# Decoder layer: the rounded high part of the squared relu written by DVE, the full square by ACT

## The diff under test

DVE's product now writes `hh`, in fp32r, in place of `hf`. ACT squares `rl` in float32 into `hf`, in place of copying `hf` to `hh`. The down product waits for DVE's product (`h`), the low parts wait for both. DVE's low part waits for all products that DVE has issued so far, and DVE's product for the down product of four chunks back. ACT's relu waits for its own square of two pieces back, because both use `rl`.

```diff
--- before.py
+++ after.py
@@ -203,7 +203,7 @@
         names = """pads ln_stat ln_mean ln_eps ln_pow y1 yT qc kvtok kvcp kvsq kvss kvms kvpow kvn kvtp kvnT v vv
             pq pk rq rk qadd kadd qtp ktp qT kT sc idm smx sub prb ptp pT pv rsum atn atp atT wo x1 y2 y2tp y2T
             pj rfqp rfq xo den drec x2 y3 y3tp y3T y3l cs rf rft ck kvs wh wl lg en one prbs topv topx topf dsum drc selc cmb
-            cmtp cT up rl h hh hlv hlp dn ot acc0 accp ftp base fin""".split()
+            cmtp cT up rl h hh hlv hlp dn ot acc0 accp ftp base fin hf""".split()
         S = {n: sem("s_" + n) for n in names}
 
         block = stack.enter_context(nc.Block())
@@ -508,7 +508,7 @@
                     pe.wait_ge(S["acc0"], 1) if e == 2 else pe.wait_ge(S["ot"], e - 2)
                 if c % PIECE == 0:
                     pe.wait_ge(S["wl"], NPC + c // PIECE + 1)
-                pe.wait_ge(S["hh"], n + 1)
+                pe.wait_ge(S["h"], n + 1)
                 bank = obank[e % 2][:, t]
 
                 last = j == CHUNKS - 1
@@ -673,14 +673,15 @@
                 act.wait_ge(S["up"], n + 1)
                 if n >= 2:
                     act.wait_ge(S["h"], n - 1)
+                    act.wait_ge(S["hf"], min(n - 1, nth(NSP)))
                 act.activation(rl[n % 2][:, t], ubank[c % UB][:, t], ACT.Relu).then_inc(S["rl"], 1)
 
-            def hidden_high(n):
+            def hidden_full(n):
                 c, t = piece(n), span(n)
-                act.wait_ge(S["h"], n + 1)
+                act.wait_ge(S["rl"], n + 1)
                 if c >= 4:
-                    act.wait_ge(S["dn"], c - 3)
-                act.activation(hh[:, c % 4, t], hf[:, c % 4, t], ACT.Copy).then_inc(S["hh"], 1)
+                    wait_low(act, nth(c - 4))
+                act.activation(hf[:, c % 4, t], rl[n % 2][:, t], ACT.Square).then_inc(S["hf"], 1)
 
 
             p = PAIRS - 1
@@ -690,12 +691,12 @@
             relu(0)
             relu(1)
             copy(y2T[:, :], X0[:, 0:128], "y2tp", p + 1, "y2T")
-            hidden_high(0)
+            hidden_full(0)
             query_exp(p)
             for n in range(2, AHEAD):
                 relu(n)
-                hidden_high(n - 1)
-            hidden_high(AHEAD - 1)
+                hidden_full(n - 1)
+            hidden_full(AHEAD - 1)
             y3_copies(p)
             relu(nth(0))
             act.wait_ge(S["lg"], 1)
@@ -704,7 +705,7 @@
             for c in range(1, NCH):
                 relu(nth(c))
                 if c - 1 < NSP:
-                    hidden_high(nth(c - 1))
+                    hidden_full(nth(c - 1))
                 if c in LATE_AT:
                     weights_high(2 * NPC - LATE + LATE_AT.index(c))
                 if c == 6:
@@ -760,7 +761,8 @@
                 c, t = piece(n), span(n)
                 if not on_pool(c):
                     return
-                pool.wait_ge(S["hh"], n + 1)
+                pool.wait_ge(S["h"], n + 1)
+                pool.wait_ge(S["hf"], n + 1)
                 if c >= 4:
                     pool.wait_ge(S["dn"], c - 3)
                 low(hl[:, c % 4, t], hf[:, c % 4, t], hh[:, c % 4, t], "hlp")
@@ -1035,16 +1037,17 @@
                                                 in1=tok(rl[n % 2][:, t]), op0=ALU.max, op1=ALU.mult), "h")
                     return
                 if c >= 4:
-                    v.wait_ge(S["hh"], nth(c - 4) + 1)
+                    v.wait_ge(S["dn"], c - 3)
                     wait_low(v, nth(c - 4))
-                step(v.scalar_tensor_tensor(out=hf[:, c % 4, t], in0=ubank[c % UB][:, t], scalar=0.0, in1=rl[n % 2][:, t],
+                step(v.scalar_tensor_tensor(out=hh[:, c % 4, t], in0=ubank[c % UB][:, t], scalar=0.0, in1=rl[n % 2][:, t],
                                             op0=ALU.max, op1=ALU.mult), "h")
 
             def hidden_low(n):
                 c, t = piece(n), span(n)
                 if on_pool(c):
                     return
-                v.wait_ge(S["hh"], n + 1)
+                own("h")
+                v.wait_ge(S["hf"], n + 1)
                 if c >= 4:
                     v.wait_ge(S["dn"], c - 3)
                 step(low(hl[:, c % 4, t], hf[:, c % 4, t], hh[:, c % 4, t]), "hlv")
```

## The program it belongs to

```python
x1 = x + attention(layernorm(x));  x2 = x1 + cross(layernorm(x1), ctx)      # unchanged
# feed-forward, on x_flat = layernorm(x2), 448 tokens, D=128, H=512, E=8, TOPK=2
def sq_relu(x):
    return jnp.square(jax.nn.relu(x))
probs = jax.nn.sigmoid(x_flat @ W_router)
topk_probs, topk_idx = jax.lax.top_k(probs, TOPK)
topk_probs = topk_probs / (jnp.sum(topk_probs, axis=-1, keepdims=True) + 1e-06)
combine = jnp.zeros((N, E), dtype=x.dtype).at[jnp.arange(N)[:, None], topk_idx].add(topk_probs)
out = sq_relu(x_flat @ W_sh_up) @ W_sh_down
for e in range(E):
    h = sq_relu(x_flat @ W_up[e])
    out = out + combine[:, e:e + 1] * (h @ W_down[e])
return x2 + out
```

## The kernel as it stood

| what | value |
|---|---|
| median time | 138.73 us (138.71 to 139.1) |
| profiled execution | 138.5 us, its span 136.7 us |
| granted PE clock | 1.00 |
| busy in the span: PE, DVE, ACT, POOL | 122.9, 99.4, 71.8, 52.5 us |
| busy from 95 to 130 us: PE, DVE, ACT, POOL | 34.3, 33.8, 27.3, 21.7 us of 35 |

### One profiled run, no edit

The page is one execution under the profiler, slowest core; times in us unless marked ns, Lnnn a source line. Parts: engine busy times, 40 slices in busy tenths (PEclk is TensorE's granted clock), DMA queues, the critical chain, the costliest instruction groups (busy, mean ns, idle before and its releaser), DMA issues.

```text
span 136.7 us, 3146 instructions
## 1 busy us (share of the span) xinstructions
PE 122.9 (90%) x1185; PEld 93.2 (68%) x1185; DVE 99.4 (73%) x253; ACT 71.8 (53%) x156; POOL 52.5 (38%) x52
## 2 busy tenths in 40 slices
PE   4957899999999999999989897976999999999890
PEld 2324588568665857568667685954998789999790
DVE  0614776679396647679286476899999999999953
ACT  3022126554837095543734272856898598878400
POOL 6303003250745138050601112161359949762330
PEclk9999999999999999999999999999999999999999
DMA  4899995199789977881040000000188000000002
GB/s 135 263 297 406 406 422 216 27 336 322 252 231 301 404 241 224 322 303 71 5 115 5 0 0 2 5 0 0 44 258 279 8 2 5 0 2 2 0 0 77
DMA packets 6199, 20.47 MB, mean 150 GB/s; under 512 B 776, under 2 KB 2344, under 8 KB 6184
## 3 DMA queue, kind: packets, MB, share of 16 engines
q1 hardware_dynamic: 6040, 20.14, 43.3%
q10 hardware_dynamic: 144, 0.13, 0.3%
HBM read 19.99 MB, written 0.28 MB: 148 GB/s over the span
## 4 chain that ended last, share of the span: by engine, by line
PE 45%; DVE 25%; issue 10%; ACT 7%; DMA 6%; SPq 4%; DVEq 1%; POOL 0%; ACTq 0%
DMA craw<-ctx_tr 6%; PE RA L425 5%; DVE craw L1040 5%; DVE hl L811 4%; PE K L284 4%; PE C L272 3%; ACT hh L683 3%; PE RB L402 3%; PE C L559 3%; PE RB L320 2%; ACT pT L588 2%; PE RB L446 2%; PE RA L428 2%; DVE qT L1087 2%; PE RB L324 2%
## 5 line engine op out<-in xcount | busy, mean ns | idle before, releaser
L683 ACT ACTIVATE hh<-craw 128x448 fp32r<-128x448 f32 (+2 forms) x35 | 19.0, 542 | 11.0 <-DVE craw L1040 10.6
L737 POOL TENSOR_TENSOR hl<-craw,hh 128x448 fp32r<-128x448 f32 (+2 forms) x12 | 13.3, 1112 | 19.4 <-ACT hh L683 19.4
L737 POOL TENSOR_TENSOR wul<-wraw,wuh 128x768 fp32r<-128x768 f32 x6 | 10.9, 1822 | 25.3 <-ACT wuh L606 25.3
L811 DVE TENSOR_TENSOR hl<-craw,hh 128x448 fp32r<-128x448 f32 (+2 forms) x23 | 17.6, 766 | 1.0
L737 POOL TENSOR_TENSOR wdl<-wraw,wdh 128x768 fp32r<-128x768 f32 (+1 forms) x6 | 10.6, 1772 | 7.4 <-ACT wdh L606 7.4
L726 POOL TENSOR_TENSOR rstd<-vpe,mhalf 128x1 f32<-128x1 f32 (+1 forms) x9 | 5.4, 598 | 15.3 <-DVE vpe L833 15.1
L779 POOL TENSOR_TENSOR kT<-kT,qT 128x448 f32<-128x448 f32 x7 | 9.0, 1285 | 5.0 <-DVE qT L1087 5.0
L588 ACT ACTIVATE qT<-RA 128x1024 f32<-128x1024 f32 x4 | 4.1, 1024 | 12.4 <-PE RA L312 12.4
L676 ACT ACTIVATE rt<-RA 128x448 f32<-128x448 f32 (+2 forms) x17 | 8.2, 489 | 3.9 <-PE RA L481 2.7
L284 PE MATMUL K<-craw,rft 128*32 128x129 f32 x192 | 10.1, 281 | 0.0
L1040 DVE SCALAR_TENSOR_TENSOR craw<-RA,rt 128x448 f32<-128x448 f32 (+2 forms) x16 | 8.8, 559 | 1.2 <-ACT rt L676 1.2
(11 more groups left out here) (165 smaller groups left out, 315.8 us busy)
## 6 DMA issues: line engine op xcount, KB each, us to landing
craw<-ctx_nat SPq DMA_DIRECT2D x8, 780.0 KB, 5.7
craw<-ctx_tr SPq DMA_DIRECT2D x8, 768.0 KB, 7.1
wraw<-w_up SPq DMA_DIRECT2D x6, 384.0 KB, 6.0
wraw<-w_down SPq DMA_DIRECT2D x5, 384.0 KB, 3.5
craw<-share SPq DMA_DIRECT2D x7, 224.0 KB, 4.1
pk<-pack SPq DMA_DIRECT2D x1, 388.0 KB, 5.6
pk<-pack SPq DMA_DIRECT2D x1, 256.0 KB, 2.7
wde<-w_down SPq DMA_DIRECT2D x1, 256.0 KB, 5.9
```

The source lines that it names most:

```text
L683: act.activation(hh[:, c % 4, t], hf[:, c % 4, t], ACT.Copy).then_inc(S["hh"], 1)
L737: pool.tensor_tensor(dst, src, high.bitcast(F32), ALU.subtract).then_inc(S[done], 1)
L811: return v.tensor_tensor(dst, src, h.bitcast(F32), ALU.subtract)
```

## Timing with the edit

Run time went up by 0.84%.

| kernel | median | range | ratio to the kernel before |
|---|---|---|---|
| before | 138.74 us | 137.91 to 139.93 (20 runs) | |
| changed | 139.94 us | 139.18 to 141.36 (20 runs) | 1.0084, 95% interval 1.0065 to 1.0104 |

The change costs 1.2 us. The profiled execution of the changed kernel took 139.63 us, with a span of 137.8 us against 136.7 us.

A forecast was written before the change was run, and what follows sets the result against it. The prediction took PE and DVE as nearly balanced in the expert stage, with 1.2 us bounding DVE's gain. Cost 1.2 us, gain 0.6 us, net +0.6, less 0.3 us of relu waits, gave +0.3 us: 139.0 us, range 137.8 to 139.9.

The forecast's parts named there:

- the stage is balanced between PE and DVE: Expert stage, 95 to 130 us: PE busy 34.3 us of 35, DVE 33.8, ACT only 27.3.
- PE waiting for low parts: Expert stage, matmul at L481: what ends PE's waits there is DVE's low part, not the high part; no size given.
- the clock as full: Expert stage, 95 to 130 us: PE's clock was taken as full, with no time set aside for a lower one.
- DVE's own wait costs 0.11 us: DVE's low parts in the expert stage: 11 of 18 not held by ACT's copy pay 0.11 us each, 1.2 us.
- 7 held ones gain 0.08 us each: DVE's low parts in the expert stage held by ACT's copy: 7 gain about 0.08 us each, 0.6 us.
- ACT's own wait fits ACT's slack: ACT in the expert stage: its own new wait fits its slack, so nothing was added to the sum.
- relu waits that would vanish: DVE in the expert stage: some 0.3 us of waits for the relu come off the +0.6 us.
- the holds between DVE's and POOL's low parts: Expert stage: POOL's low parts start 0.6 us earlier, colliding less with DVE's; part of the 137.7 us case; faster had chance 0.30.
- the new wait of a product for the down product four chunks back: DVE's product in the expert stage: PE is already past that down product, so no cost was added.
- slower for likelier than faster: Whole kernel: chances were slower 0.38, within 0.3% 0.32, faster 0.30.

## Looking back

### Why the time rose by 1.2 us and not by 0.3 us

**The main cause.** For each chunk of hidden units DVE multiplies (the product), ACT squares the relu (the Square), and DVE or POOL subtracts the two (the low part), which PE needs last. The change brings two waits of an engine for its own newest instruction: DVE's low part waits for DVE's newest product, and ACT's relu for ACT's newest Square. It takes both to make the loss. The changed kernel takes 139.94 us. With only DVE's wait loosened, so that the low part waits for the product of its own chunk, it takes 138.01 us. With only ACT's wait loosened, by a third relu buffer, it takes 138.23 us, and with both loosened 138.14 us. All three are faster than the 138.74 us of the kernel before. So DVE's rounded product beside ACT's Square is worth about 0.4% of the time, and its two new waits lose that and 0.8% more.

**Why they do not add.** With both waits loosened, PE is busy without a gap from 95 to 128 us, and so it is with DVE's alone loosened: PE is the limit and more room on DVE buys nothing. The kernel before has no such room. DVE's wait alone, added to it, costs 0.97% (0.66 to 1.27%), and ACT's alone 1.05% (0.67 to 1.42%). The four cases with one wait or none, and the changed kernel with two, fit one reading: the new pairing gives room for about one such wait. That reading was not measured apart from these times.

**Where the time goes.** DVE's stream from its first product of chunk 5 to the last one takes 38.19 us, 1.16 us more than before. By kind of step, 0.75 us of that lie between a product and the low part behind it (19 steps, 12.36 against 11.61 us), and 0.31 us between two products, where DVE now waits up to 0.41 us for a relu. By place, nearly all of it is there by 105 us. Counted from chunk 5, DVE is 0.06 us ahead of the kernel before at the product of chunk 12, 0.39 us behind at chunk 13, 1.27 us behind at chunk 14, and 1.17 us behind at the end. In between, in the changed kernel,

```profile
102.57 0.62 DVE L1042 SCALAR_TENSOR_TENSOR hh<-RB,rt 128x448 fp32r<-128x448 f32 x1 [0.41 <-ACT rt L677]
103.12 1.15 POOL L781 TENSOR_TENSOR kT<-kT,qT 128x448 f32<-128x448 f32 x1
103.23 1.52 DVE L813 TENSOR_TENSOR hl<-craw,hh 128x448 fp32r<-128x448 f32 x1
```

the late relu puts DVE's low part behind an add of POOL (the sum over the experts, kT), and it takes 1.52 us in place of 0.63 us; before, it started 0.04 us ahead of that add. So in this trace most of the delay does not arise where the two waits stand, but at one place where they have shifted DVE behind POOL. PE then waits for low parts:

```profile
106.98 0.47 PE L481 MATMUL K<-hl,wdh 128*128 128x448 f32 x1 [0.70 <-DVE hl L813]
```

With POOL made to let DVE go first there, and both own waits kept, the changed kernel took 139.37 us, 0.57 us less. The two of its 11 executions with a mean granted clock of 0.996 or more took 138.80 and 138.93 us, against 139.62 us (median of five) for the changed kernel at such a clock; two executions are few, but by them the race is most of the loss at the full clock. The reverse test is harsher than the race itself: in the kernel before, with no own wait, DVE was made to wait for the end of that add. It fell 2.3 us behind at this place, against 0.9 us in the changed kernel, and the time was 139.72 us.

The Trainium skill, page "SBUF — State Buffer", section "SBUF: two separate sides", says that a DVE instruction with two SBUF inputs and a GpSimd instruction that reads SBUF exclude each other, and that the first to start keeps the port to its end. The traces agree in both orders: the low part is stretched to 1.52 us when the add is first, and the add from 1.15 to 1.60 us when the low part is.

**The clock takes a part.** The profile after is of an execution at the full clock, in which the loss is 0.9 us (139.62 against 138.70 us, medians of executions with a mean granted clock of at least 0.995). In 15 of 20 executions of the changed kernel the mean clock was only 0.976 to 0.988, and their median was 140.19 us. The own waits cost without this, too. At a mean clock of 0.995 or more the medians are 137.98 us with DVE's wait loosened (4 executions), 138.07 us with ACT's loosened (7), and 139.85 us with ACT's wait alone added to the kernel before (6).

**The prediction, step by step.**

- It said that the stage is balanced between PE and DVE, with PE waiting for low parts. That held: PE's waits for DVE's low parts grew from 1.4 to 2.5 us, and vanish from 100 to 110 us with DVE's own wait loosened.
- It took the clock as full. That held in 5 of 20 executions of the changed kernel; in the others a lower clock went with some 0.6 us more. The prediction had no term for it.
- It said that DVE's own wait costs 0.11 us where ACT's copy had not held the low part, 11 times, and that 7 held ones gain 0.08 us each, a net 0.6 us. The mechanism held, the size was a little low: every step is now 0.65 us, and the sum rose by 0.75 us.
- It said that ACT's own wait fits ACT's slack, and took 0.3 us off for relu waits that would vanish. **This step failed.** ACT is busy only 27.2 us of the 33 us from 95 to 128 us, but it works in stretches in which it has to catch up, and there relu to relu rose from 0.89 to 1.12 us. DVE's idle time for the relu did not vanish; one such wait of 0.41 us stands just ahead of the lost race. Loosening this wait alone took 1.7 us off the changed kernel, and adding it alone to the kernel before cost 1.05%. An average of slack over the stage was taken for slack at each point.
- It took the holds between DVE's and POOL's low parts as a way in which the time could fall. At the place that decided it they were a way in which it rose: a shift of 0.15 us, from 0.04 us ahead of POOL's add to 0.11 us behind it, changed which engine is held.
- It said that the new wait of a product for the down product four chunks back costs nothing. No wait of DVE's products for PE shows in the changed kernel's list of waits, so this held.
- It held slower for likelier than faster, and it was slower. The size was missed: 0.3 us were forecast, 1.2 us measured, and 139.94 us lies just above the range's upper end of 139.9 us.

**What stays open.** How much of the loss comes from the race near 103 us in each execution is not settled, since one profile stands behind each kernel. Why the clock is lower in most executions of the changed kernel is not shown either. The traces of three variants of the changed kernel have it at about half from 94 to 96 us, behind a stretch in which PE is little busy. Ahead of 93 us the changed kernel loses about 0.7 us in the stretch of the expert choice (8.19 us against 7.50 us from the first product of the last two sequences to the combine weights; 7.90 us with both waits loosened). There small instructions of DVE run beside POOL's low parts, which now start earlier: a conversion of 128x8 elements takes 1.12 us in place of 0.16 us, and a small one-input instruction 1.69 us in place of 0.17 us. This was not tried by itself.

### What to carry to other kernels

When an operand moves from one engine to another, look at what its buffer hazards turn into. A wait for another engine may become a wait of the engine for its own last instruction, and that costs at each turn: 0.11 us on DVE and 0.22 us on ACT here. A wait for the older instruction that is really meant, or one buffer more, takes it away; here each of the two edits turned 0.8% slower into 0.4 or 0.5% faster. Look also at what the shift does to two engines that can hold each other: here 0.15 us at one place grew to 0.9 us. Where two engines are nearly balanced, judge slack in the stretch where the engine has to catch up, not by its mean.

### What the runs showed of the hardware

- DVE: an instruction behind another without a wait starts 0.54 us after it though that one lasts 0.62 us; with a wait for it, 0.65 us. ACT: 0.47 us without and 0.69 us with, for 0.57 us of work. The Trainium skill, page "ScalarE: Activation LUTs", section "What ACT_TABLE_LOAD costs", has neighbouring ACTIVATEs overlap by about 93 ns. The trace shows 0.10 us (0.57 less 0.47).
- The order in which a low part of DVE and an add of POOL start, 0.04 us one way or the other, decided which of them took about 0.5 to 0.9 us longer.
- One-input instructions of DVE were held by POOL as well: in the changed kernel a CAST of 128x8 elements took 1.12 us (0.16 us before) and ended 0.03 us after a low part of POOL; a TENSOR_SCALAR of 128x4 took 1.69 us (0.17 us before) and ended 0.03 us after POOL's low part of weights.
- The clock of PE: with DVE's wait loosened, the granted clock from 94 to 96 us was 0.51, the lower level of 1.2 GHz, after PE had been busy for 0.73 us of the 2 us ahead of it. In the kernel before it stayed at 1.00 after 0.69 us of these 2 us. With POOL made to yield in the changed kernel PE was busy for 0.05 us from 92 to 94 us, and the clock was 0.93 there and 0.50 in the next 2 us. The windows with DVE's wait loosened:

```profile
92.00:94.00 2.00, 0.73 (x6) 0.57 (x6) 1.93 (x8) 1.11 (x3) 0.00 (x0) 1.00 0.00 0
94.00:96.00 2.00, 2.00 (x7) 1.49 (x5) 2.00 (x5) 1.89 (x5) 0.00 (x0) 0.51 0.01 1
96.00:98.00 2.00, 2.00 (x8) 1.81 (x7) 2.00 (x5) 1.52 (x4) 1.15 (x1) 0.64 0.10 28
```

  Matmuls then started 0.37 us apart in place of 0.20 us, and this kernel still had the lowest median of those run several times.
